# Tokenizer: keys and values on four 64x64 quarters of TensorE, softmax shares spread through a DRAM scratch

**Trace summary.** One profiled execution on the slowest core, in us unless ns is written; L12 is line 12 of the kernel. 1 busy time (PEld: TensorE's weight loads), 2 busy tenths in 40 slices (PEclk: granted clock), 3 DMA queues, 4 the chain that ended last, 5 costly groups with the idle time before them and its releaser, 6 DMA issues. The chain is left out here.

```text
span 2533.4 us, 34980 instructions
## 1 busy us (share of the span) xinstructions
PE 2221.0 (88%) x10812; PEld 1175.7 (46%) x10812; DVE 1819.8 (72%) x3849; ACT 1523.0 (60%) x2714; POOL 455.7 (18%) x311
## 2 busy tenths in 40 slices
PE   6999999999999788888777777887869999999997
PEld 3555555555555456565444445554522323322232
DVE  3888888788888555555699947567567777777776
ACT  4665656565666367777577755665635555555553
POOL 4454544444454000000000010010000000000000
PEclk9999999999999888998799978998879999999998
DMA  4232232323231000000000010000000000000000
GB/s 187 80 100 99 89 108 84 113 82 114 81 116 47 13 1 1 0 0 0 1 1 0 0 25 1 0 0 0 0 1 1 9 8 4 8 4 8 8 5 13
DMA packets 44945, 89.32 MB, mean 35 GB/s; under 512 B 26192, under 2 KB 40528, under 8 KB 40528
## 3 DMA queue, kind: packets, MB, share of 16 engines
q1 hardware_dynamic: 44880, 88.52, 10.4%
HBM read 71.71 MB, written 4.19 MB: 30 GB/s over the span
## 5 line engine op out<-in xcount | busy, mean ns | idle before, releaser
L1882 DVE SCALAR_TENSOR_TENSOR mo_hid<-psum,mo_nb,mo_gbs 128x1024 f32<-128x1024 f32 x256 | 328.2, 1282 | 138.3 <-ACT mo_gbs L1751 97.6
L1751 ACT ACTIVATE mo_gbs<-psum 128x1024 f32<-128x1024 f32 x256 | 261.0, 1020 | 226.2 <-PE psum L1654 226.2
L1669 PE MATMUL psum<-mo_hid,mo_w2c 128*64 128x512 f32 x1024 | 276.1, 618 | 7.5 <-DVE mo_hid L1882 5.3
L548 ACT ACTIVATE tok_wide<-psum 128x512 f32<-128x512 f32 x256 | 152.6, 596 | 211.6 <-PE psum L250 208.2
L250 PE MATMUL psum<-tok_x,tok_wkc 128*128 128x256 f32 x1024 | 263.1, 392 | 17.9 <-ACT tok_qs L569 17.1
L250 PE MATMUL psum<-tok_x,tok_wvc 128*128 128x256 f32 x1024 | 265.4, 381 | 0.6 <-DVE tok_zp L634 0.6
L1663 PE MATMUL psum<-mo_hs,mo_stage 64*128 64x512 f32 x1024 | 264.1, 594 | 0.3 <-DVE mo_dsel L1937 0.3
L634 DVE TENSOR_TENSOR tok_zp<-psum,tok_wide 128x512 f32<-128x512 f32 x256 | 175.3, 685 | 118.1 <-PE psum L250 117.7
L250 PEld LDWEIGHTS psum<-tok_x,tok_wkc 128*128 128x128 f32 x1024 | 181.4, 189 | 85.1 <-ACT tok_qs L569 30.0
L250 PEld LDWEIGHTS psum<-tok_x,tok_wvc 128*128 128x128 f32 x1024 | 196.6, 192 | 39.1 <-DVE tok_zp L634 2.1
L1403 POOL TENSOR_TENSOR ho_mr<-ho_vps,ho_tab 128x256 f32<-128x256 f32 x32 | 23.2, 726 | 945.0 <-ACT ho_vps L1352 944.9
(11 more groups left out here) (299 smaller groups left out, 4292.3 us busy)
## 6 DMA issues: line engine op xcount, KB each, us to landing
tok_x<-x SPq DMA_DIRECT2D x32, 2048.0 KB, 7.6
tok_stack<-tok_part SPq DMA_DIRECT2D x384, 32.0 KB, 1.9
out<-mo_yb SPq DMA_DIRECT2D x64, 64.0 KB, 1.6
weights_sb<-weights_in SPq DMA_DIRECT2D x1, 1789.0 KB, 9.2
consts_sb<-consts SPq DMA_DIRECT2D x1, 1170.0 KB, 5.3
mo_stage<-experts_up SPq DMA_DIRECT2D x2, 512.0 KB, 6.3
mo_wdown<-experts_down SPq DMA_DIRECT2D x1, 512.0 KB, 8.7
```

The source lines that it names most:

```text
L548: A(wide[:, (c % 3) * CH:(c % 3 + 1) * CH], ps[:, WIDE[c % 2], :], ACT.Copy).then_inc(S["wide"], 1)
L1669: m = mm(ps[64 * img:64 * img + 64, Y, :], w2c[:, C * e:C * e + C], hid[e % 2][:, UT * img:UT * img + UT], start=False, stop=(e == NE - 1))
L1751: A(images(gbs[e % 2]), ps[:, GB:GB + 2, :], ACT.Copy).then_inc(S["gbs"], 1)
L1882: V.scalar_tensor_tensor(images(hid[e % 2]), ps[:, at:at + 2, :], nb1[:, e:e + 1], images(gbs[e % 2]), ALU.max, ALU.mult)\
```

**Starting point.**

| what | before |
|---|---|
| time, median of 3 runs | 2534.39 us (2531.97 to 2535.96) |
| time of the profiled execution, its span | 2535.57 us, 2533.4 us |
| granted TensorE clock, mean of the span | 0.948 |
| TensorE (PE) busy over the span | 2221.0 us, 88% |
| VectorE (DVE) busy | 1819.8 us, 72% |
| ScalarE (ACT) busy | 1523.0 us, 60% |
| GpSimd (POOL) busy | 455.7 us, 18% |
| DMA, issue to landing of one x load (2048 KB) | 7.6 us |
| DMA, the same of one stack move (32 KB) | 1.9 us |

**Reference program.**

```python
x = features.reshape(b, c, h, s, w, s)                      # s = 4
reduce_feats = x.mean((3, 5)).reshape(b, c, hw).transpose(0, 2, 1)
unf = x.transpose(0, 1, 2, 4, 3, 5).reshape(b, c, hw, n).transpose(0, 2, 3, 1)
q = _ln(reduce_feats, ln_q_w, ln_q_b) @ Wq.T                # 8 heads of 8 channels
kv = _ln(unf, ln_kv_w, ln_kv_b) @ Wkv.T
k, v = (kv[0], kv[1])
attn = jax.nn.softmax(jnp.einsum('bhpd,bhpnd->bhpn', q * scale, k), axis=-1)
aggre = jnp.einsum('bhpn,bhpnd->bhpd', attn, v)
return reduce_feats + aggre @ proj_w.T + proj_b
```

**Patch.** Keys and values are made together. The two 64x64 blocks of the key weight stay on the diagonal of TensorE's array; those of the value weight go to the two quarters off the diagonal, so that a value of the image on partitions 0 to 63 comes out on partitions 64 to 127 and the other way round. The projection weight and the selection rows are crossed accordingly. A step of pair n makes key chunk j-1 of pair n+2 (at j = 0 the last key chunk of pair n+1) beside value chunk j of pair n.

The split into bf16 parts, the stack, the spreading matmuls and ScalarE's copies of their results are gone. The shares stay one f32 tile; one DMA writes it to DRAM, and eight DMAs, one for each chunk, read it back with each row written to the 8 partitions of its head. The image loads are cut in two halves, means, squares and queries are prepared three pairs ahead (two before), the pooling is cut in halves, and all engines' lists are laid out anew.

```diff
+def crossed(m):
+    m = np.asarray(m, np.float32)
+    out = np.zeros((2 * m.shape[0], 2 * m.shape[1]), np.float32)
+    out[: m.shape[0], m.shape[1]:] = m
+    out[m.shape[0]:, : m.shape[1]] = m
+    return out
...
-                row = 16 * a + 8 * img + h
+                row = 16 * a + 8 * (1 - img) + h
...
-    w.add("tok_wp", twice(np.asarray(x["L0_tok_proj_w"]).T))
+    w.add("tok_wp", crossed(np.asarray(x["L0_tok_proj_w"]).T))
...
-LAG = 5
+AHEAD = 3
+SHIFT = 1
...
-    KEY, VALUE, WIDE = (2, 3), (0, 1), (6, 7)
-    VAR, SCORE = 4, 5
-    QUERY, MEAN, PROJ = 3, 2, 0
-    x_in = [sem(f"x_in{s}") for s in range(NX)]
-    moved = [sem("moved_hi"), sem("moved_mid")]
-    moved_lo = [sem(f"moved_lo{g}") for g in range(NG)]
+    KEY, VALUE = (2, 3), (0, 1)
+    VAR, SCORE, QUERY, MEAN = 4, 5, 6, 7
+    PROJ = QUERY
...
+        for n in range(-AHEAD, NX):
+            step(n, n // NX, n % NX)
         with eng.Fori(1, NP // NX - 1) as i:
             for s in range(NX):
-                step(i, s, NX)
-        for s in range(NX):
-            step(NP // NX - 1, s, NX - 1 - s)
+                step(i * NX + s, i, s)
+        for n in range(NP - NX, NP):
+            step(n, n // NX, n % NX)
+    def keyed(n, s, j):
+        return (n + 2, (s + 2) % NX, j - SHIFT) if j >= SHIFT else (n + 1, (s + 1) % NX, NCH + j - SHIFT)
...
+        def put_shares(m, s):
+            sp.wait_ge(S["share"], m + 1)
+            for c in range(NCH):
+                sp.wait_ge(wide_in[c], past(m * 16 - 16))
+            sp.dma_start(shared[s % 2], share[:, :]).then_inc(put, 16)
+        def spread_shares(m, s, c):
+            row = 32 * (c % NG) + 16 * (c // NG)
+            if c == 0:
+                sp.wait_ge(put, m * 16 + 16)
+            sp.wait_ge(S["zmul"], past(m * NCH - NCH + c + 1))
+            sp.dma_start(wide[:, c * CH:(c + 1) * CH],
+                         shared[s % 2, row:row + 16, :].unsqueeze(1).broadcast_to([16, HD, CH])).then_inc(wide_in[c], 16)
...
+        def step(n, i, s):
+            more = there(n) and (not isinstance(n, int) or n + NX < NP)
+            if more:
+                sp.wait_ge(S["vx"], n * NCH + 4)
+                load(s, 0, i * NX + (NX + s))
+            if there(n + 1):
+                put_shares(n + 1, (s + 1) % NX)
+                for c in range(NCH):
+                    spread_shares(n + 1, (s + 1) % NX, c)
+            if more:
+                sp.wait_ge(S["vx"], n * NCH + NCH)
+                load(s, 1, i * NX + (NX + s))
...
+        def weights_of(m, s):
+            pool.wait_ge(S["exp"], m + 1)
+            pool.wait_ge(S["rstd"], m + 1)
+            pool.wait_ge(S["share"], m)
+            G.tensor_tensor(attn[:, :], score[:, :], rstd[:, (s % 2) * CH:(s % 2 + 1) * CH], ALU.mult).then_inc(S["er"], 1)
+        def step(n, i, s):
+            a, sa = n + AHEAD, (s + AHEAD) % NX
+            loads = 16 * (i + (s + AHEAD) // NX + 1)
+            if there(a):
+                pool.wait_ge(x_in[sa][0], loads)
+                pool.wait_ge(S["base"], past(a - 3))
+                pool.wait_ge(S["qc"], past(a - 3))
+                first_rows(a, sa, 0)
+                pool_rest(a, sa, 0)
+                pool.wait_ge(x_in[sa][1], loads)
+                first_rows(a, sa, 1)
+            if there(n + 1):
                 weights_of(n + 1, (s + 1) % NX)
-            if ahead > 2:
-                pool_pair(n + 3, (s + 3) % NX, 16 * i + 16 * ((s + 3) // NX + 1))
+            if there(a):
+                pool_rest(a, sa, 1)
...
-        def value(n, s, c):
-            if c == 0:
-                for k in range(PARTS - 1):
-                    pe.wait_ge(moved[k], n * (16 * NG) + (16 * NG))
-            if c < NG:
-                pe.wait_ge(moved_lo[c], n * 16 + 16)
-            if c < 2:
-                pe.wait_ge(S["wide"], n * NCH)
-            else:
-                pe.wait_ge(S["wide"], n * NCH + c - 1)
-            R = 32 * PARTS
-            at = ((s % 2) * NG + c % NG) * CH
-            mm(ps[:, WIDE[c % 2], :], spread[0:R, (c // NG) * P:(c // NG + 1) * P], stack[0:R, at:at + CH]).then_inc(S["wide_mm"], 1)
-            if c == 0:
-                pe.wait_ge(S["tok"], n)
-            elif c == 1:
-                pe.wait_ge(S["zmul"], n * NCH)
-            else:
-                pe.wait_ge(S["zmul"], n * NCH + c - 1)
-            pixel_mm(ps[:, VALUE[c % 2], :], wvc[:, :], s, c).then_inc(S["vx"], 1)
...
+        def quarter_mm(bank, w, slot, c, k, img, crossed):
+            n = STRIDE * IMG
+            at = slot * PIX + c * CH + k * n
+            lo = 64 * img
+            o = 64 - lo if crossed else lo
+            v = xt[lo:lo + 64, at:at + n].rearrange("p (i w j) -> p w i j", i=STRIDE, w=SIDE, j=STRIDE)
+            return mm(ps[o:o + 64, bank, k * n:(k + 1) * n], w[lo:lo + 64, lo:lo + 64], v)
+        def keys_and_values(n, s, j):
+            m, ms, c = keyed(n, s, j)
+            has_key, has_value = there(m), there(n)
+            if has_key:
+                pe.wait_ge(S["kq"], past(m * NCH + c - 1))
+            if has_value:
+                pe.wait_ge(S["zmul"], past(n * NCH + j - 1)).then_inc(S["free"], 1)
+            for k in range(CH // (STRIDE * IMG)):
+                if has_key:
+                    for img in range(2):
+                        last = quarter_mm(KEY[c % 2], wkc, ms, c, k, img, False)
+                    if k:
+                        last.then_inc(S["kx"], 1)
+                if has_value:
+                    for img in range(2):
+                        last = quarter_mm(VALUE[j % 2], wvc, s, j, k, img, True)
+                    if k:
+                        last.then_inc(S["vx"], 1)
+        def step(n, i, s):
+            a, sa = n + AHEAD, (s + AHEAD) % NX
+            loads = 16 * (i + (s + AHEAD) // NX + 1)
+            for j in range(NCH):
+                keys_and_values(n, s, j)
+                if j == 0 and there(a):
+                    mean_mm(a, sa, 0, loads)
+                if j == SHIFT and there(n + 1):
+                    score_mm(n + 1, 1)
+                if j == 2:
+                    if there(n - 1):
                         project(n - 1)
-                    if c >= LAG:
-                        value(n, s, c - LAG)
-                score_mm(n + 1, 4)
-            else:
-                project(n - 1)
-                for c in range(NCH - LAG):
-                    value(n, s, c)
-            for c in range(LAG):
-                value(n, s, NCH - LAG + c)
-                if ahead > 1:
-                    ahead_of(n + 2, (s + 2) % NX, i * 16 + 16 * ((s + 2) // NX + 1), c)
+                    if there(a):
+                        var_mm(a, 0)
+                if j == 3 and there(a):
+                    mean_mm(a, sa, 1, loads)
+                if j == 5:
+                    if there(n + 2):
+                        score_mm(n + 2, 0)
+                    if there(a):
+                        pe.wait_ge(S["pooled"], 2 * a + 2)
+                        pe.wait_ge(S["qs"], a)
+                        if there(n - 1):
+                            pe.wait_ge(S["tok"], n)
+                        mm(ps[:, QUERY, 0:TOK], K("centre"), pooled[:, sa * TOK:(sa + 1) * TOK]).then_inc(S["qc"], 1)
+                if j == 6 and there(a):
+                    pe.wait_ge(S["qsq"], a + 1)
+                    mm(ps[:, QUERY, TOK:2 * TOK], K("mean"), qsq[:, :]).then_inc(S["qv"], 1)
+                    var_mm(a, 1)
+                if j == 7 and there(a):
+                    pe.wait_ge(S["qa"], a + 1)
+                    mm(ps[:, QUERY, TOK:2 * TOK], W("tok_wq"), qa[:, :]).then_inc(S["qq"], 1)
...
-        def middle_part(m):
-            act.wait_ge(S["rest"], m + 1)
-            act.wait_ge(moved[1], m * (16 * NG))
-            A(part[1][:, :], attn[:, :], ACT.Copy).then_inc(S["mid"], 1)
...
-        def spread_weights(n, c):
-            act.wait_ge(S["wide_mm"], n * NCH + c + 1)
-            act.wait_ge(S["zmul"], past(n * NCH + c - 2))
-            A(wide[:, (c % 3) * CH:(c % 3 + 1) * CH], ps[:, WIDE[c % 2], :], ACT.Copy).then_inc(S["wide"], 1)
...
+        def step(n, i, s):
+            a, sa = n + AHEAD, (s + AHEAD) % NX
+            loads = 16 * (i + (s + AHEAD) // NX + 1)
+            if there(a):
+                squares(a, sa, 0, loads)
+            if there(n):
+                base_of(n, s)
+            if there(n + 1):
+                exp_pair(n + 1)
+            if there(a):
+                squares(a, sa, 1, loads)
+                mean_square(a)
+                query_square(a)
+                query_rstd(a)
+            if there(n + 2):
+                rstd_of(n + 2, (s + 2) % NX)
+            if there(a):
+                query(a, sa)
...
-            dve.wait_ge(S["wide"], n * NCH + c + 1)
-            dve.wait_ge(S["zred"], past(n * NCH + c - 2))
+            dve.wait_ge(wide_in[c], n * 16 + 16)
+            dve.wait_ge(S["zred"], past(n * NCH + (c - 1 if c < 2 else c - 2)))
```

(233 more changed lines are left out.)

164 lines of the change are left out of this document (18 added, 146 removed).

**Effect.** The kernel now needs 1.8% more time.

The changed kernel took 2578.62 us (median of 4 runs, 2576.69 to 2581.39), the kernel before 2534.22 us beside it. The ratio is 1.0177, with a 95% interval of 1.0159 to 1.0194: 44 us slower.

What follows compares the result with a forecast made beforehand. TensorE falls to 15 or 16 us per pair, so VectorE bounds: 20.2 us plus about 2 for the chain and handovers gives about 22.4 per pair, 3.4 less; times 32 is 109 us, less a few: 2430 us, 2385 to 2495.

Steps and rivals of the forecast that it cites:

- the chain at the end of a step: TensorE waits for VectorE's query norm, then ScalarE 0.61, TensorE 0.70, chunk 1.1, some 0.8 hidden; about 2 us with handovers.
- Quarters side by side: On TensorE, the sixteen instructions of a quartered chunk, keys and values together, take some 1.1 us; removes about 8 us per pair.
- The way to a slower kernel that the prediction named: Quarters sharing rows do not overlap: TensorE near 24 us per pair, about 26.6 with the chain, 2560 us; slower 0.09.
- TensorE's relief: In the tokenizer, TensorE loses about 8 us per pair from chunks and 2 to 3 from spreading matmuls, leaving 15 or 16.
- VectorE's own work: In the tokenizer, VectorE's 20.9 us per pair lose one product of 0.69, which leaves 20.2 us.
- The DMA route: Shares have some 8 us before the first value needs them; two DMA hops at 1.9 us each fit.

**Why the prediction was wrong.**

The forecast was 2430 us (2385 to 2495), with TensorE relieved and VectorE the new bound at about 22.4 us per image pair; 2578.62 us was measured, against 2534.22 before, with 27.35 us per pair against 25.8.

**The main cause.** The change put VectorE's query norm (the normalised mean of each patch, from which the query is made) behind the last sum of a step, while TensorE's list needs the query before it may start the next step. TensorE ran dry for 4.5 us in every pair, its granted clock fell to half (0.53 in the 4.7 us after the gap), and VectorE then waited for it: 4.6 of its 6.3 us of idle per pair are waits before the key product. With the norm moved before the last chunk, and nothing else, VectorE's idle time was 2.9 us per pair and the kernel took 2502.14 us, 76 us less. The second cause is a collision of VectorE and GpSimd: VectorE's product of the shares took 2.35 us instead of 0.69, because it met GpSimd's addition in each pair. With GpSimd's addition held back until the shares were made, the product took 0.691 us and the kernel 2527.59 us, 51 us less. With both edits it took 2445.59 us. Either edit by itself turns the loss of 44 us into a small gain.

**The step that failed.** The prediction put the chain at the end of a step, together with all handovers between engines, at about 2 us per pair; VectorE was idle for 6.3. It also put nothing for a collision of VectorE with GpSimd, which cost 1.7 us per pair.

**Quarters side by side: right.** That a quartered chunk with keys and values takes about 1.1 us was read from matmuls on column groups before the change. The trace after shows its sixteen instructions from 411.50 to 412.60 us. The way to a slower kernel that the prediction named, quarters that do not overlap, did not happen; the kernel got slower in another way.

**TensorE's relief: too large by 3 us.** TensorE was to fall from 25.1 us of work per pair to 15 or 16. The trace shows 20.6 in the changed kernel, part of it at half clock, and 18.2 with both edits at a clock of 0.93. The forecast had taken away the full durations of single instructions, which overlap in a full TensorE. Kernel before:

```profile
400.88 0.39 PE L250 MATMUL psum<-tok_stack,tok_spread 96*128 96x512 bf16 x1
401.10 1.03 PE L250 MATMUL psum<-tok_x,tok_wvc 128*128 128x256 f32 x4
402.06 1.06 PE L250 MATMUL psum<-tok_x,consts_sb 128*32 128x512 f32 x8
```

The spreading matmul took up 0.22 us of TensorE and not 0.385, the value chunk 0.96 and not 1.03. The sum did not use the figure, since VectorE was to be the bound, but it leaves TensorE a smaller lead than was thought.

**VectorE's own work: right but for the collision.** It was put at 20.2 us per pair. With GpSimd's addition held back the trace shows 25.4 us per pair less 6.0 of idle, 19.4; with both edits, where a little of the collision is left, 19.7. Why it is less than forecast was not looked into. The prediction looked only at which operations go and come; it did not ask which operation of GpSimd now runs beside which of VectorE. The Trainium skill, page SBUF — State Buffer, section "SBUF: two separate sides", says that the two engines share one pair of ports under an exclusive lock held for the whole instruction, and that a VectorE operation with two SBUF inputs takes part in it against a GpSimd operation that reads SBUF. The traces agree: of VectorE's products, those with one input in PSUM kept 0.68 us throughout, the one with two inputs in SBUF ended 0.55 us after GpSimd's addition, and it went to 0.69 us when the addition was moved.

**The chain at the end of a step: seen, but priced at less than half.** The prediction followed it from the norm through ScalarE and TensorE's query product to the first chunk. Of VectorE's idle, 4.6 us per pair are this chain. Three things were missing. First, it used durations from a kernel whose TensorE was always busy. In the drained kernel the query product took 1.22 us and not 0.70, the chunk 2.0 and not 1.1. Nine matmuls that nothing reads, put into the gap, brought these back to the full clock and VectorE's idle time from 6.3 to 4.2 us per pair; the kernel then took 2557.15 us. The Trainium skill, page TensorE: Matmul & The Clock Gate, "Part 1: The HAM clock gate", describes half rate as the resting state that activity lifts; the granted clock of 1.00, 0.71, 0.53 and again 1.00 around the gap agrees. Second, the chain was followed only to the first chunk. TensorE has lost its lead there, so the means between the first and second chunk (1.64 us) also land in front of VectorE, with a wait of 1.30 us; at the full clock this wait was 0.73. Third, another 1.5 us per pair belong to no part of this chain: VectorE's first sum over pixels waits for the projection of the pair before, which stands behind TensorE's third chunk. That wait, 1.43 us in a step, stayed with the early norm, with the added matmuls and with both edits. The prediction had no term for it.

**The DMA route: right that it fits, with a hop too short.** The prediction took 1.9 us for each of two hops; the write took 2.0 us, a spreading DMA 4.8. Still the product of the values waited only 1.0 us in the whole kernel for its spread shares, although 1 MB of x took 7.4 us to land where 2 MB had taken 7.6. That load came late for GpSimd, which waited some 13 us per pair; no wait of VectorE in the changed kernel is traced to it. It began to cost when the norm was moved: TensorE then waited 30.7 us for x in 400 us. How far the extra traffic holds up the best of these kernels was not tried.

**What stays open.** With both edits a pair takes 22.5 us in the stretch from 300 to 700 us and 23.0 on average, close to the 22.4 forecast, but the agreement is partly luck: it took two edits that the forecast did not know of, VectorE's work was put too high by 0.5 us, and the 2.8 us of idle that remain are half made of a wait that was not foreseen. That wait, for the projection, is read from the trace and no run isolates it. The single steps of the kernel with the early norm vary between 22 and 26.5 us, for which the moving collision and the late x are argued from the trace only.

**What to carry to other kernels.**

When a bottleneck is relieved, follow each engine's fixed list across the turn of the loop: a small operation that another engine needs early, placed last, takes away the relieved engine's lead, and the time of the restart has to be priced at the clock of an engine that has been idle. List which long GpSimd operations will run beside VectorE operations with both inputs in SBUF, since a new order can make them meet in every step. A reordered kernel that is slower in sum may hold a good change: here one moved operation and one added wait were worth 133 us, three times the loss.

**What was not expected of the hardware.**

Sixteen f32 matmuls of 64x256 on four quarters, two of them on the same rows at a time, took 1.1 us, the same as eight of 128x512 on four column groups (1.06 us). The collision looked like a stop until the other engine's end and not like a shared speed, and it also reached the neighbour: GpSimd's next addition took 1.61 us (at 409.69) in place of 1.27.
